# Two softmax shifts wholly on GpSimd, a rearranged first recurrent step, and later conditioning products, in a fused AdaLN, attention and GRU kernel

**Profiler page.** The page is one execution under the profiler, slowest core; times in us unless marked ns, Lnnn a source line. Parts: engine busy times, 40 slices in busy tenths (PEclk is TensorE's granted clock), DMA queues, the critical chain, the costliest instruction groups (busy, mean ns, idle before and its releaser), DMA issues.

```text
span 466.8 us, 13469 instructions
## 1 busy us (share of the span) xinstructions
PE 434.6 (93%) x5446; PEld 355.5 (76%) x5446; DVE 336.7 (72%) x1012; ACT 242.2 (52%) x562; POOL 104.9 (22%) x124
## 2 busy tenths in 40 slices
PE   6779699999999999999999868999999999999994
PEld 4547467787786777877778658789998999999984
DVE  5563869778697787877889963667686867667665
ACT  1444556749567485585766453444444444444431
POOL 6241533335425354351341220000000000000000
PEclk8979899999999999999999899999999999999999
DMA  8611422512415134141311200000010101010001
GB/s 298 259 39 36 134 83 63 154 31 78 136 48 155 38 84 136 48 115 29 89 42 53 69 4 0 2 1 24 24 40 7 46 1 47 0 46 23 24 24 67
DMA packets 34268, 30.36 MB, mean 65 GB/s; under 512 B 4128, under 2 KB 29344, under 8 KB 34208
## 3 DMA queue, kind: packets, MB, share of 16 engines
q1 hardware_dynamic: 34208, 29.51, 20.0%
HBM read 16.91 MB, written 8.39 MB: 54 GB/s over the span
## 4 chain that ended last, share of the span: by engine, by line
PE 81%; DVE 12%; ACT 3%; issue 3%; POOL 1%; DVEq 0%; POOLq 0%; ACTq 0%
PE ps_a L1074 11%; PE ps_s L1280 6%; PE ps_t L1280 6%; PE ps_o L1280 6%; PE ps_m L1165 6%; PE ps_t L1136 5%; PE ps_s L1123 5%; PE ps_s L1252 5%; PE ps_a L1083 5%; PE ps_t L1252 5%; PE ps_a L1252 4%; PE ps_m L1252 4%; PE ps_o L1147 3%; PE ps_a L1021 3%; PE ps_m L1157 2%
## 5 line engine op out<-in xcount | busy, mean ns | idle before, releaser
L474 POOL TENSOR_TENSOR sc<-masked,mx 128x512 f32<-128x512 f32 x32 | 46.4, 1449 | 124.7 <-DVE mx L802 124.7
L1074 PE MATMUL ps_a<-yT_r,w_qkv_r 128*128 128x512 f32 x192 | 52.8, 426 | 0.9 <-ACT yT_r L530 0.9
L794 DVE COPY_PREDICATED masked<-kst,ps_s 128x512 f32<-128x512 int32 x64 | 43.9, 734 | 3.4 <-PE ps_s L1123 3.2
L1074 PEld LDWEIGHTS ps_a<-yT_r,w_qkv_r 128*128 128x128 f32 x192 | 37.3, 202 | 11.6 <-issue 3.1
L564 ACT ACTIVATE sc<-sc 128x512 f32<-128x512 f32 x64 | 37.0, 622 | 8.4 <-DVE sc L808 7.0
L802 DVE TENSOR_REDUCE mx<-masked 128x16 f32<-128x512 f32 x64 | 40.4, 672 | 0.0
L662 ACT ACTIVATE zg<-ps_t,brz 128x128 f32<-128x128 f32 x64 | 20.1, 364 | 38.7 <-PE ps_t L1280 38.7
L937 DVE SCALAR_TENSOR_TENSOR rg<-ps_o,vec,rg 128x128 f32<-128x128 f32 x64 | 19.5, 347 | 27.1 <-PE ps_o L1280 23.2
L496 ACT ACTIVATE pT<-ps_t 128x512 f32<-128x512 f32 x64 | 35.0, 602 | 6.7 <-PE ps_t L1136 5.9
L1123 PE MATMUL ps_s<-kbd,qn 64*32 64x256 f32 x1024 | 36.3, 382 | 0.6 <-DVE masked L794 0.6
L1280 PEld LDWEIGHTS ps_s<-hT,w_hh 128*128 128x128 f32 x256 | 33.1, 191 | 4.5 <-DVE hT L955 2.4
(11 more groups left out here) (123 smaller groups left out, 857.0 us busy)
## 6 DMA issues: line engine op xcount, KB each, us to landing
xf<-in_x_feat SPq DMA_DIRECT2D x8, 512.0 KB, 4.1
xg<-in_x_tok SPq DMA_DIRECT2D x8, 512.0 KB, 4.9
kbd<-kn SPq DMA_DIRECT2D x128, 32.0 KB, 1.9
v_dram<-vn SPq DMA_DIRECT2D x16, 256.0 KB, 2.7
vbd<-v_dram SPq DMA_DIRECT2D x64, 64.0 KB, 2.0
out_feat<-ost SPq DMA_DIRECT2D x16, 256.0 KB, 2.0
w_qkv<-in_wqkv SPq DMA_DIRECT2D x1, 768.0 KB, 7.5
w_ih<-in_wih SPq DMA_DIRECT2D x1, 768.0 KB, 10.3
```

What stands on the lines that cost most here:

```text
L474: nc.gpsimd.tensor_tensor(shifted, kept, m.unsqueeze(2).to_broadcast([P, NH // 2, S]), ALU.subtract).then_inc(sc_sub[1], 1)
L794: nc.vector.copy_predicated(kept, keep.unsqueeze(1).to_broadcast([P, NH // 2, S]), ps_s[:, h * 512:(h + 1) * 512].rearrange("p (h k) -> p ...
L1074: last = nc.tensor.matmul(bank, w_qkv_r[a][:, c, first_col + m * P:first_col + (m + 1) * P], yT_r[b][:, c, :], start=(a == b == c == 0), s ...
```

**Timings so far.**

| | before |
|---|---|
| median time | 467.66 us |
| profiled execution, its time / its span | 468.63 us / 466.8 us |
| TensorE busy | 434.6 us (93%) |
| VectorE busy | 336.7 us (72%) |
| ScalarE busy | 242.2 us (52%) |
| GpSimd busy | 104.9 us (22%) |
| chain that ended last | PE 81%, DVE 12%, ACT 3%, issue 3% |

**Task.**

```python
# x: [128, 32, 256], cond: [128, 256]
# 1. conditioned norm: 8 block sums per sequence attend to one query
block = x.reshape(B, 8, 4, E).sum(2)
keys  = rmsnorm(block @ Wk.T) * rms_weight
a     = softmax(keys @ cond[1])
z     = x + ((a @ block) @ Wo.T)[:, None, :]
y     = (z - mean(z)) / sqrt(var(z) + eps) * gamma + beta
# 2. causal attention with 32 heads of 8, ALiBi slope on the scores
q, k, v = split(y @ W_attn + b_attn)
x = x + (softmax(mask(q @ k.T / sqrt(8)) + alibi) @ v) @ W_proj + b_proj
# 3. a GRU over the 32 tokens, then a linear layer, added to x
h = cond
for t in range(32):
    r = sigmoid(x[:, t] @ W_ih_r + h @ W_hh_r + b);  z = sigmoid(... same with z ...)
    n = tanh(x[:, t] @ W_ih_n + b_ih + r * (h @ W_hh_n + b_hh))
    h = (1 - z) * n + z * h
    hs[:, t] = h
out = x + hs @ (W * scale).T + ffn_bias
```

**Patch.** Four things are changed. The shift of tiles 29 and 30 (NT - 3 and NT - 2), both halves, goes to GpSimd; VectorE leaves it out for them. The low halves of the GRU weights are written by GpSimd and no longer by VectorE. In the tile steps, TensorE's spread product of the conditioning (third step of a group) comes after the scores and the transpose of the attention output, its column product (second step) after the transposes of the probabilities, and VectorE masks the scores ahead of adding the spread product. At the hand-over to the GRU, the state product of the reset gate of step 0 is issued right behind the last product with v; the input products of the r and z gates of step 0 are float32 products straight from x, and the rounded fills begin with step 1; ScalarE makes one small sigmoid ahead of the last tile's copy, and rounds the third pair of inputs behind the first reset gate.

```diff
--- before.py
+++ after.py
@@ -39,6 +39,7 @@
 QUADS = S // 4
 DMA = 16
 LO_ROW = 32
+POOL_SHIFTS_ALL = (NT - 3, NT - 2)
 MH = LO_ROW + GB
 
 
@@ -116,6 +117,7 @@
         minus_half = sb("minus_half", [P, GT])
         minus_one = sb("minus_one", [P, GT])
         carrier = sb("carrier", [P, 3])
+        table_probe = sb("table_probe", [P, 1])
         eps_t = sb("eps_t", [P, GT])
         wqr = sb("wqr", [P, E])
         w_kwo = sb("w_kwo", [P, C, 2 * E])
@@ -469,10 +471,18 @@
             inverse_std(1)
             def softmax_shift(n):
 
-                _, kept, shifted, m = halves(n % 2)[1]
-                pool.wait_ge(sc_max, 2 * n + 2)
-                nc.gpsimd.tensor_tensor(shifted, kept, m.unsqueeze(2).to_broadcast([P, NH // 2, S]),
-                                        ALU.subtract).then_inc(sc_sub[1], 1)
+                for h in range(2) if n in POOL_SHIFTS_ALL else (1,):
+                    _, kept, shifted, m = halves(n % 2)[h]
+                    pool.wait_ge(sc_max, 2 * n + h + 1)
+                    nc.gpsimd.tensor_tensor(shifted, kept, m.unsqueeze(2).to_broadcast([P, NH // 2, S]),
+                                            ALU.subtract).then_inc(sc_sub[h], 1)
+
+            def rest_of_gru_weights(i):
+
+                w, w_r = (w_ih[:, i, :], [r[:, i, :] for r in w_ih_r]) if i < C else (
+                    w_f[:, :, :], [r[:, :, :] for r in w_f_r])
+                pool.wait_ge(w_hi, i + 1)
+                nc.gpsimd.tensor_tensor(w_r[1], w, w_r[0], ALU.subtract).then_inc(w_lo, 1)
 
             softmax_shift(0)
             for g in range(NG):
@@ -488,6 +498,8 @@
                         block_sums(g + 3, l_xf, DMA * (g + 1))
                     if i == 2 and g + 2 < NG:
                         inverse_std(g + 2)
+                    if g == NG - 2 and i > 0:
+                        rest_of_gru_weights(i - 1)
 
 
         @block.scalar
@@ -652,15 +664,19 @@
             for g in range(NG):
                 for i in range(GT):
                     tile_step(g, i)
+            nc.scalar.activation(table_probe[:, :], vec[:, 0:1], ACT.Sigmoid)
             attn_out(NT - 1)
 
-            def gates(t):
-
-                for gate, dst, mm, done, b0 in (("r", rg, g_r, s_r, 0), ("z", zg, g_z, s_z, 2)):
-                    act.wait_ge(mm, t + 1)
-                    for c in range(C):
-                        nc.scalar.activation(dst[:, c, :], gate_part(gate, c, t), ACT.Sigmoid,
-                                             bias=brz[:, b0 + c:b0 + c + 1]).then_inc(done, 1)
+            def sigmoid(t, gate):
+
+                dst, mm, done, b0 = {"r": (rg, g_r, s_r, 0), "z": (zg, g_z, s_z, 2)}[gate]
+                act.wait_ge(mm, t + 1)
+                for c in range(C):
+                    nc.scalar.activation(dst[:, c, :], gate_part(gate, c, t), ACT.Sigmoid,
+                                         bias=brz[:, b0 + c:b0 + c + 1]).then_inc(done, 1)
+
+            def candidate(t):
+
                 for c in range(C):
                     act.wait_ge(npre_done, C * t + c + 1)
                     nc.scalar.activation(ng[:, c, :], npre[:, c, :], ACT.Tanh).then_inc(n_done, 1)
@@ -680,11 +696,15 @@
                              ).then_inc(x_hi, 1)
 
             act.wait_ge(x1_out, C * (B // TB))
-            for u in range(3):
+            for u in range(2):
                 round_input(u)
             act.wait_ge(w_ready, 3)
             for t in range(S):
-                gates(t)
+                sigmoid(t, "r")
+                if t == 0:
+                    round_input(2)
+                sigmoid(t, "z")
+                candidate(t)
                 round_state(t)
                 if t % 2 == 0 and t + 6 < S:
                     round_input(t // 2 + 3)
@@ -879,13 +899,6 @@
             nc.vector.tensor_tensor(brz[:, :], vec[:, V_BIH:V_BIH + 4], vec[:, V_BHH:V_BHH + 4],
                                     ALU.add).then_inc(w_ready, 1)
 
-            def rest_of_gru_weights(i):
-
-                w, w_r = (w_ih[:, i, :], [r[:, i, :] for r in w_ih_r]) if i < C else (
-                    w_f[:, :, :], [r[:, :, :] for r in w_f_r])
-                dve.wait_ge(w_hi, i + 1)
-                nc.vector.tensor_tensor(w_r[1], w, w_r[0], ALU.subtract).then_inc(w_lo, 1)
-
             def tile_step(g, i):
 
                 n = GT * g + i
@@ -896,10 +909,10 @@
                     cond_sums(g + 2)
                 if norm_ahead and i == 1:
                     cond_normalise(g + 2)
+                if n + 1 < NT:
+                    softmax_mask(n + 1, (n + 1) % 2)
                 if norm_ahead and i == 2:
                     add_proj(g + 2, ps_a)
-                if n + 1 < NT:
-                    softmax_mask(n + 1, (n + 1) % 2)
                 if norm_ahead and i == 0:
                     cond_scores(g + 2)
                 if norm_ahead and i == 1:
@@ -908,13 +921,12 @@
                     token_stats(g + 2)
                 if n + 1 < NT:
                     softmax_max(n + 1, (n + 1) % 2)
+                if n + 1 < NT and n + 1 not in POOL_SHIFTS_ALL:
                     softmax_shift(n + 1, (n + 1) % 2)
                 if norm_ahead and i == 0:
                     cond_shift(g + 2)
                 if norm_ahead and i == 2:
                     mean_and_variance(g + 2)
-                if g == NG - 2 and 0 < i:
-                    rest_of_gru_weights(i - 1)
                 if n > 0:
                     residual(n - 1, (n - 1) // GT, (n - 1) % GT)
                 if norm_ahead and i == 1:
@@ -1206,22 +1218,38 @@
             pe.wait_ge(b_out_done, 1)
             scores(0, 0, 0, first=True)
 
+            def from_state(t, gates, first=False):
+
+                old = hT[:, (t + 1) % 2, :, :]
+                for which in gates:
+                    done = {"r": g_r, None: g_n, "z": g_z}[which]
+                    col = {"r": 0, "z": E, None: 2 * E}[which]
+                    for c in range(C):
+                        for m in range(C):
+                            dst = gate_part(which, m, t) if which else ps_o[:, m * B:(m + 1) * B]
+                            last = nc.tensor.matmul(dst, w_hh[:, c, col + m * P:col + (m + 1) * P], old[:, c, :],
+                                                    start=c == 0 and (first or (which is None and m == 0)),
+                                                    stop=(c == C - 1),
+                                                    skip_group_check=True)
+                    if not first:
+                        last.then_inc(done, 1)
+
             def tile_step(g, i):
 
                 n = GT * g + i
                 last_group, norm_ahead = g + 1 == NG, g + 2 < NG
                 if i == 0 and not last_group:
                     transpose_y(g + 1, norm_ahead and g > 0)
-                if norm_ahead and i == 2:
-                    pe.wait_ge(q_out, 2 * g + 4)
-                    spread_proj(g + 2, ps_a)
                 if n + 1 < NT:
                     scores(n + 1, (n + 1) // GT, (n + 1) % GT)
                 if n > 0:
                     transpose_attn(n - 1)
+                if norm_ahead and i == 2:
+                    pe.wait_ge(q_out, 2 * g + 4)
+                    spread_proj(g + 2, ps_a)
+                transpose_probs(n, n % 2, first=(n == 0))
                 if norm_ahead and i == 1:
                     cond_col(g + 2)
-                transpose_probs(n, n % 2, first=(n == 0))
                 if n > 0:
                     project_out(n - 1)
                 if norm_ahead and i == 0:
@@ -1238,6 +1266,10 @@
                 if norm_ahead and i == 0:
                     pe.wait_ge(c_sub, g + 3)
                 probs_v(n, g, i)
+                if n == NT - 1:
+                    pe.wait_ge(l_gru, 4 * DMA)
+                    pe.wait_ge(sc_out, 2 * NT)
+                    from_state(0, ("r",), first=True)
 
             for g in range(NG):
                 for i in range(GT):
@@ -1256,31 +1288,32 @@
 
             GATE_COL = {"r": 0, "z": E, "n": 2 * E}
 
-            def from_input(gate, m, t, read):
+            def last_in_bank(gate, m, t):
 
                 last = t
                 while last + 1 < S and slot_of(gate, m, last + 1) != 0:
                     last += 1
+                return last
+
+            def from_input_exactly(gate, t):
+
+                for m in range(C):
+                    for c in range(C):
+                        last = nc.tensor.matmul(
+                            gate_part(gate, m, t).rearrange("p (g b) -> p g b", g=NG),
+                            w_ih[:, c, GATE_COL[gate] + m * P:GATE_COL[gate] + (m + 1) * P], xf[:, c, :, t, :],
+                            start=False, stop=(c == C - 1), skip_group_check=True)
+                return last
+
+            def from_input(gate, m, t, read):
+
+                last = last_in_bank(gate, m, t)
                 slots = slice(slot_of(gate, m, t) * B, (slot_of(gate, m, last) + 1) * B)
```

(37 more changed lines are left out.)

**After the run.** The edit saved 1.6% of the run time.

The kernel after the change takes 460.83 us (median of 4 runs, 459.2 to 461.41) against 468.14 us before in the same comparison: ratio 0.9839, 95% interval 0.9801 to 0.9877. The medians lie 7.3 us apart (7.5 us by the ratio), and the time is inside the forecast range.

A forecast was written before the change was run, and what follows sets the result against it. The prediction took TensorE to bound the groups, idle about 0.6 us of each 31 us. Its terms, 2.6 + 1.3 + 0.9 = 4.8 us with nothing for the shifts, gave 462.8 us, range 460.3 to 465.9.

The forecast's parts named there:

- Conditioning order: In the groups: up to 3.6 us of TensorE's idle time go, some returns as other waits; 2.6 us counted.
- GRU weights off VectorE: Last step of group 6: moving w_f's low half to GpSimd frees about 1.3 us of TensorE's 1.69 us wait.
- Two shifts on GpSimd: Last tiles: VectorE saves 0.68 us per shift, second exponential comes about 0.8 us later; counted nothing, plus or minus 0.5.
- Hand-over: Start of GRU: float32 products avoid the 1.40 us input wait, but a bare chain precedes step 2; net about 0.9 us.
- The feared other side: Tiles: later shifts and spread-product additions delay exponentials and v products beyond the idle time removed; 469.5 us, slower 0.04.

**Why the prediction was right, and which of its terms were not.**

The time fell from 468.14 to 460.83 us, because TensorE, the engine that bounds this kernel, lost less time at three places: 2.96 us in the groups, 2.51 us around the last tiles and 2.48 us at the hand-over to the recurrent steps, each from start to start in the two traces. In the groups it is two short waits that went; around the last tiles it is one wait together with a fall of the clock behind it; at the hand-over it is a wait for rounded inputs, and work that now stands in an idle time. The softmax shifts of two tiles, put wholly on GpSimd, gave nothing that could be timed: without that move the kernel took 460.84 us. The forecast was 462.8 us with a range of 460.3 to 465.9 us, from a sum of 4.8 us; the medians lie 7.3 us apart. The direction held, and the range too, with 0.5 us to spare at its lower end, but three of the four terms were mis-sized or wrongly argued.

**Conditioning order: forecast 2.6 us, measured 3.0 us.** The forecast took the two waits of 0.3 us in each of six groups, 3.6 us, and kept 1.0 us back for other waits. That is what happened: both waits went, and a new one of 0.2 us for the normalised output of attention came. A group takes 29.52 us instead of 29.99 us (from 59.38 to 88.90 us, and from 59.56 to 89.55 us). With the old order put back in the new kernel the six groups took 3.26 us longer and the kernel 463.88 us, 3.05 us more, and the two waits of 0.30 us were back. The gain reaches the end, as TensorE is full in the groups (busy for 30.3 to 30.4 of some 31 us). This is the largest of the three parts.

**GRU weights off VectorE: forecast 1.3 us; 3.0 us in the step that had the wait, half of it a fall of the clock.** The forecast counted TensorE's wait of 1.69 us for the normalised output, which VectorE's 1.55 us operation on the weights caused; it is down to 0.18 us. It missed that in the kernel before TensorE's clock fell behind this wait to the lower level (1.2 GHz), for about 3 us: eight transposes took 1.76 us instead of 1.04 us and eight projections 1.92 us instead of 1.06 us. The step of that tile went from 7.79 us to 4.77 us. Moved alone in the old kernel, the weights brought a ratio of 0.9957 (2.0 us less, 1.0 to 3.0) and a step of 4.75 us. With the weights back on VectorE in the new kernel, the wait was 2.20 us, but the clock stayed at 1.00, the step took 6.15 us, and the time was only 0.4 us longer, which is within the noise. So about 1.4 us of the gain belong to the wait, and the other 1.5 us hang on whether the clock falls. The Trainium skill, on the page "TensorE: Matmul & The Clock Gate", section "What's actually happening", says that the gate sets the clock by how busy TensorE has been recently. The traces agree only in part: waits of 1.69 us (with a pause of 0.49 us just ahead) and of 2.30 us at this place were followed by 0.50, while one of 2.20 us here, and one of 1.87 us three tile steps on in the new kernel, were not. What decides between them stays open.

**Two shifts on GpSimd: forecast 0, no difference in the times, for other reasons.** The forecast priced two shifts at 2 x 1.43 = 2.86 us. They took 2.06 us: 1.43 us is the price beside VectorE's own shift, and with that one gone a shift takes 1.05 us. So the second exponential comes late by less than forecast and holds TensorE's transposes up by only about 0.1 us (1.15 us instead of 1.04 us in two traces), and VectorE's shorter chain saves 0.6 us over the three last tile steps (12.72 and 12.75 us in two traces against 13.38 us with the shifts split). In the trace of the new kernel an idle time of 0.82 us in the transposes of tile 29, for which the profile shows no cause ("issue"), hides that; at first sight it looks like a wait for the exponential, which had ended 0.98 us before TensorE went on. Such issue waits were also seen at other places, and the timing (460.83 and 460.84 us) shows neither of the two. The Trainium skill, on the page "Advanced Engine Details and Errata", section "GPSIMD Details", says that GpSimd shares a read and a write interface with VectorE, with conflicts when VectorE's operation has two SBUF inputs. The trace agrees: both shifts read two tensors in SBUF, and the 1.43 us beside VectorE's shift became 1.05 us in the four halves where it was gone and VectorE took maxima and added the residual instead.

**Hand-over: forecast 0.9 us, measured 2.48 us.** The earlier start was read rightly: the forecast took TensorE's wait of 1.40 us for rounded inputs as the gain, and the first input product now comes 1.04 us behind the start of the candidate's state product instead of 2.46 us, 1.42 us earlier. The failed step is the one behind it: with a net of 0.9 us, the forecast let the new order lose some 0.5 us of this again, since the chain behind the last z product stands bare ahead of step 2. It gained 1.06 us more instead: from the first input product to step 2 it took 15.49 us before (283.09 to 298.58 us) and 14.43 us after (276.02 to 290.45 us). Up to the first state product of step 1 it went from 10.47 to 8.03 us, 2.44 us less. Of this, 0.81 us is the reset gate's state product of step 0, which now runs in an idle time ahead of the hand-over, where TensorE had waited 0.92 us for the last tile's normalised output; the way from that tile's product with v to the candidate's state product is 3.62 us with and without it. The forecast has no term for that. The rest comes from the shorter input products and the fills that go with them. From the first state product of step 1 to that of step 2 it went from 5.02 to 6.40 us, 1.38 us more, which is nearly all the z fill of 1.46 us put in between. The chain behind the last z product is not bare: the candidate's fill of 1.64 us stands in it, and it takes 3.24 us to step 2 before and after, in which TensorE is idle for 0.56 us before and 0.79 us after. With the old hand-over in the new kernel this stretch cost the full 2.48 us again (18.94 us, 462.56 us in all), and the new one alone in the old kernel gave the same 2.48 us (16.47 us, ratio 0.9939). The early state product was not tried without the rest.

The feared other side, late shifts and late additions that hold up TensorE by more than the idle time removed, did not come: where both halves of the shifts were on GpSimd, the exponentials cost the transposes about 0.1 us a tile, and no wait of TensorE for the later additions shows up in the groups.

**What to carry to other kernels.**

Where one engine is full, look for its shortest waits that return in every round: two of 0.3 us were worth 3 us here, for a mere change of order behind work that was ready. For a stretch of matrix products add up the distances from start to start, not the lengths of the rows, which overlap: a group of eight state products is shown as 1.06 us, but the next one starts 0.90 us later (291.44 and 292.34 us). And before an operation is put on GpSimd, ask what VectorE does at that moment: the measured length may be that of two operations in each other's way.

**What the runs showed of the hardware that was not expected.**

- A shift of 128x512 float32 on GpSimd takes 1.43 us beside VectorE's own shift, and 1.05 us without it.
- A wait of 1.69 us and one of 2.30 us of TensorE were followed by some 3 us at the lower clock; one of 2.20 us at the same place and one of 1.87 us later in the tiles were not. The same step took 7.79 and 7.90 us with the fall and 6.15 us without it.
- Waits of TensorE shown as issue, 0.2 to 1.1 us long, fall on different work in kernels that have the same code there: 0.82 us in the transposes of tile 29 in the kernel after, 1.09 us there with the old conditioning order, none there in the six other traces. A pause of 0.5 us in the scores ahead of TensorE's wait in the step of tile 28 stands in the traces of the kernels before and after, and in none of the six others.
- The stretch up to the first tile's product with v took from 57.64 to 60.46 us in the eight traces. One time of one run says nothing about parts below 2 us; the stages of the trace agree to 0.5 us where the code is the same and no issue wait or fall of the clock is in them (17.60 and 18.07 us from tile 24 to 27 at most), and most of them to 0.3 us.
